# Local attention: the table of sines read from PSUM while queries and keys are turned, and one PSUM bank for both batches' turned queries

## The edit

After the norms of the first step ScalarE copies the table of sines to the fourth bank of batch 1, and VectorE reads it there in all 8 steps. That bank held batch 1's turned queries until now; both batches' turned queries now go to the fourth bank of batch 0 (`TQ`), so that TensorE, before it writes them in step u, waits until ScalarE has copied those of step u - 1. The unread matmuls always go to batch 0's banks. Nothing else changes.

```diff
+        tabS_psum = bank[1][3].rearrange("p (t a d) -> p t a d", t=NT, a=2)
+        TQ = bank[0][3]
...
+        tab_psum = sem("tab_psum")
@@ loc_pe @@
                 if t:
                     pe.wait_ge(qkT_sb[b], n)
+                if u:
+                    pe.wait_ge(qkT_sb[1 - b], NT * l + (u - 1) // B + 1)
                 pe.wait_ge(v_sb[b], n + 1)
 
                 for part in (rotA, rotB):
                     for c in range(NPAIR):
-                        te.matmul(bank[b][3][:, c * P:(c + 1) * P], part[b][:, 0, 2 * c:2 * c + 2, :], ident[:, :],
+                        te.matmul(TQ[:, c * P:(c + 1) * P], part[b][:, 0, 2 * c:2 * c + 2, :], ident[:, :],
...
-                        te.matmul(bank[b][0 if u + 2 == B * NT else 3][:, :], ones_sq[:, :], W["lLqkv"][:, l, 0:LHD],
+                        te.matmul(bank[0][0 if u + 2 == B * NT else 3][:, :], ones_sq[:, :], W["lLqkv"][:, l, 0:LHD],
@@ loc_act @@
             norms(0)
+            act.wait_ge(tab_ready, l + 1)
+            act.wait_ge(yT_sb[1], YT_AT.index(k) + 1)
+            sc.activation(tabS_psum, tabS, ACT.Copy).then_inc(tab_psum, 1)
             squares(1)
             norms(1)
...
-                sc.activation(qrT[b][:, :, t * P:(t + 1) * P], bank[b][3][:, :].rearrange("p (c q) -> p c q", c=NPAIR),
+                sc.activation(qrT[b][:, :, t * P:(t + 1) * P], TQ.rearrange("p (c q) -> p c q", c=NPAIR),
                               ACT.Copy)
@@ loc_dve @@
-            dve.wait_ge(tab_ready, l + 1)
+            dve.wait_ge(tab_psum, l + 1)
...
                     ins = v.tensor_tensor(rotB[b][:, :, :, h * H2:(h + 1) * H2],
                                           qn[b][:, :, :, (1 - h) * H2:(2 - h) * H2],
-                                          tabS[:, t, :, h * H2:(h + 1) * H2].rearrange("p a (u d) -> p a u d", u=1)
+                                          tabS_psum[:, t, :, h * H2:(h + 1) * H2].rearrange("p a (u d) -> p a u d", u=1)
                                           .to_broadcast([P, 2, LH, H2]), ALU.mult)
```

## What the kernel has to compute

```python
def rotate_half(x):
    x1, x2 = jnp.split(x, 2, axis=-1)
    return jnp.concatenate([-x2, x1], axis=-1)

def rotary_xpos(q, k):
    ...
    q = q * cos * scale + rotate_half(q) * sin * scale
    k = k * cos / scale + rotate_half(k) * sin / scale
    return (q, k)

def _layer(x, wqkv, qs, ksc, wo, lg, lb, w1, b1, w2, b2):
    h = shift_token(x)
    q, k, v = jnp.split(h @ wqkv, 3, axis=-1)
    ...
    q = l2norm(q) * qs
    k = l2norm(k) * ksc
    q, k = rotary_xpos(q, k)
    o = local_attention(q, k, v)
    x = x + o @ wo
    ...
```

## The kernel as it stood

| | before |
|---|---|
| time, median of 3 runs | 599.19 us (599.02 to 599.42) |
| the profiled execution: its own time | 598.61 us |
| the profiled execution: span of the trace | 596.8 us |
| TensorE (PE) busy | 524.8 us, 88% of the span |
| VectorE (DVE) busy | 386.7 us, 65% |
| ScalarE (ACT) busy | 260.0 us, 44% |
| GpSimd (POOL) busy | 130.4 us, 22% |
| product with the sines, DVE line 1932 | 32 instructions, 39.3 us, mean 1267 ns, idle before them 0.1 us |
| product with the cosines, POOL line 1624 | 32 instructions, 47.8 us, mean 1515 ns |

### Its profile

The page is one execution under the profiler, slowest core; times in us unless marked ns, Lnnn a source line. Parts: engine busy times, 40 slices in busy tenths (PEclk is TensorE's granted clock), DMA queues, the critical chain, the costliest instruction groups (busy, mean ns, idle before and its releaser), DMA issues. The chain is left out here.

```text
span 596.8 us, 9669 instructions
## 1 busy us (share of the span) xinstructions
PE 524.8 (88%) x3812; PEld 339.1 (57%) x3813; DVE 386.7 (65%) x891; ACT 260.0 (44%) x571; POOL 130.4 (22%) x153
## 2 busy tenths in 40 slices
PE   4899779666999999999989799988999799978897
PEld 3555357435555466666664456657764466667754
DVE  5687878798676855445685799635353499544452
ACT  2155574242245222222244464356642544476641
POOL 4721103100200100000150178810010177500010
PEclk9999879678999999999999999979999999999999
DMA  9400000000000000000420000500000000400000
GB/s 307 188 2 0 2 1 1 0 1 0 2 1 2 0 1 1 1 1 0 173 87 1 0 1 1 127 1 2 1 3 0 0 2 14 113 2 3 1 2 35
DMA packets 6087, 16.07 MB, mean 27 GB/s; under 512 B 2144, under 2 KB 3177, under 8 KB 5274
## 3 DMA queue, kind: packets, MB, share of 16 engines
q1 hardware_dynamic: 6042, 15.46, 8.1%
HBM read 11.20 MB, written 0.52 MB: 20 GB/s over the span
## 5 line engine op out<-in xcount | busy, mean ns | idle before, releaser
L393 POOL TENSOR_TENSOR rstd<-veps,neg_half 128x4 f32<-128x4 f32 x20 | 21.2, 1061 | 344.3 <-DVE veps L359 344.3
L1624 POOL TENSOR_TENSOR rotAbuf<-qnbuf,wdT_buf 128x512 f32<-128x512 f32 x32 | 47.8, 1515 | 40.7 <-issue 29.2
L1658 PE MATMUL bank<-late_buf,yT 128*128 128x512 f32 x96 | 44.7, 600 | 7.4 <-ACT yT L1794 4.4
L1512 ACT ACTIVATE big<-bank,w_mb 128x512 f32<-128x512 f32 x32 | 22.0, 687 | 59.5 <-PE bank L1452 59.5
L1572 DVE SCALAR_TENSOR_TENSOR big<-bank,w_mb,big 128x512 f32<-128x512 f32 x32 | 24.0, 750 | 31.4 <-ACT big L1512 31.4
L1861 ACT ACTIVATE prT<-bank,mx 128x128 f32<-128x128 f32 x128 | 34.6, 394 | 12.7 <-DVE mx L1948 12.7
L1932 DVE TENSOR_TENSOR rotBbuf<-qnbuf,wtmp 128x512 f32<-128x512 f32 x32 | 39.3, 1267 | 0.1
L1948 DVE TENSOR_REDUCE mx<-bank 128x4 f32<-128x512 f32 x32 | 20.6, 686 | 28.6 <-PE bank L1720 28.6
L767 DVE TENSOR_REDUCE qnbuf<-bank 128x8 f32<-128x616 f32 (+1 forms) x36 | 35.4, 1012 | 3.3 <-PE bank L563 2.6
L1489 PEld LDWEIGHTS bank<-late_buf,big 128*128 128x128 f32 x256 | 30.6, 192 | 6.6 <-issue 6.5
L1451 PE MATMUL bank<-yT,late_buf 128*128 128x512 f32 x64 | 33.1, 599 | 0.0
(11 more groups left out here) (305 smaller groups left out, 1157.2 us busy)
## 6 DMA issues: line engine op xcount, KB each, us to landing
late_buf<-in_mL SPq DMA_DIRECT2D x3, 1024.0 KB
big<-big SPq DMA_DIRECT2D x4, 520.0 KB, 5.7
big<-big SPq DMA_DIRECT2D x4, 390.0 KB, 3.9
late_buf<-in_lLqkv SPq DMA_DIRECT2D x1, 1536.0 KB, 6.7
w_keys<-in_keys SPq DMA_DIRECT2D x1, 979.5 KB
w_query<-in_query SPq DMA_DIRECT2D x1, 768.0 KB, 6.4
late_buf<-in_lLw SPq DMA_DIRECT2D x1, 682.0 KB, 8.6
X<-in_x SPq DMA_DIRECT2D x2, 256.0 KB, 5.0
```

Source lines behind the costliest of these rows:

```text
L1624: gp.tensor_tensor(rotA[b][:, a, :, :], qn[b][:, a, :, :], tabC[:, t, a:a + 1, :].to_broadcast([P, LH, LD]), ALU.mult)\
L1658: ins = te.matmul(bank[b][j][:, :], yT[b][:, t * P:(t + 1) * P], W["lLqkv"][:, l, j * LHD:(j + 1) * LHD], start=True, stop=True)
```

## On the chip

Run time went down by 1.0%.

| | before | after |
|---|---|---|
| time, median | 599.31 us (599.02 to 599.75, 4 runs) | 593.19 us (592.26 to 593.68, 4 runs) |
| ratio to before | | 0.9895, 95% interval 0.9878 to 0.9913 |
| the profiled execution: time, span | 598.61, 596.8 us | 592.26, 590.5 us |
| VectorE busy | 386.7 us | 373.3 us |
| GpSimd busy | 130.4 us | 122.5 us |

The kernel is faster by 6.1 us. Time is now compared from the start of one step's first TensorE matmul (the first of the eight with the cosine part of the queries) to that of another.

What follows compares the result with a forecast made beforehand. VectorE bounds the turning steps at 5.27 us, then TensorE at 4.80. Steps 0 to 5 gain 4.7 us in both layers, with step 0 6.1 us, less some 0.3 us for copy and bank: 593.4 us, range 591.9 to 596.3.

Steps and rivals of the forecast that it cites:

- The main cause: Turning steps: VectorE's sine pair is long beside GpSimd's products on SBUF; table in PSUM takes it from 2.54 to about 1.35 us.
- That VectorE set the step before: Turning steps before the change: VectorE is busy through nearly all of a step's 5.27 us and sets the pace.
- That TensorE would take over at 4.80 us: Steps 0 to 5: TensorE then sets the pace, each step gains 0.47 us, not 1.2; 2.35 us a layer.
- The first step of each layer: Step 0: a shorter sine product gains perhaps 0.2 us in the first layer, some 1.2 us in the second.
- The step that failed: ScalarE's copy of the sine table and the shared bank's wait: some 0.3 us taken off the gain for both.
- VectorE's new step: Turning steps after the change: VectorE's own step would be near 4.1 us.

## Looking back

### Why the prediction was right in its size and cause, and which terms were off

The measured gain is 6.1 us (599.31 to 593.19 us), and 593.4 us were predicted. Each of the two local-attention stages (layers) turns queries and keys in 8 overlapping steps, 0 to 7; the change acts there. Steps are measured from the start of one's first TensorE matmul to that of another.

**The main cause** is that VectorE's sine products no longer wait for GpSimd's cosine products. In the kernel before they run at the same time and take turns. The instructions one by one, before the change, from the timeline:

```profile
354.38 1.27 POOL L1624 TENSOR_TENSOR rotAbuf<-qnbuf,wdT_buf 128x512 f32<-128x512 f32 x1 [0.36 <-DVE qnbuf L1917]
```
```profile
355.35 0.86 DVE L1932 TENSOR_TENSOR rotBbuf<-qnbuf,wtmp 128x512 f32<-128x512 f32 x1
```
```profile
355.62 1.72 POOL L1624 TENSOR_TENSOR rotAbuf<-qnbuf,wdT_buf 128x512 f32<-128x512 f32 x1
356.13 1.76 DVE L1932 TENSOR_TENSOR rotBbuf<-qnbuf,wtmp 128x512 f32<-128x512 f32 x1
```

Read them as a queue. GpSimd's first ends at 355.65, and VectorE's first, begun at 355.35, ends 0.56 us after that. GpSimd's second has 1.27 us of work and ends at 357.34, so it did it from 356.07 on, when VectorE's first was about through. VectorE's second ends at 357.89, 0.55 us after GpSimd's. These numbers fit engines that take turns, each standing until the other is all but through, and not two that run at half speed side by side: GpSimd's first kept its 1.27 us although VectorE had begun, and VectorE's two need 0.56 and 0.55 us more behind GpSimd, where one takes 0.68 us alone. This is what the Trainium skill says in "SBUF — State Buffer", section "SBUF: two separate sides": a VectorE operation with two SBUF inputs and a GpSimd operation that reads SBUF need one port pair, and "the other fully blocks". The trace agrees with the turns, with the numbers above, save that some 0.13 us of a blocked instruction overlap. With one operand in PSUM the pair takes 1.27 us, and all 32 products 675 to 689 ns, beside GpSimd or not; the prediction had 1.35 us for the pair, from the normalisation's 1.29. With the sines read from SBUF again, and all else of the change kept, the kernel took 599.41 us, no different from before (ratio 1.0005, 0.9980 to 1.0029). With the sines in SBUF and GpSimd's product cut to an eighth it took 592.9 us (ratio 0.9901, 0.9879 to 0.9923), as fast as the change. So the conflict between the two products is the cause, shown from both sides. That it lies in a port is the Trainium skill's account; the runs show the turns.

**That VectorE set the step before** held. It had work in nearly all of its 5.27 us. With eight matmuls (0.89 us) left out of each of TensorE's steps in the kernel before, steps 0 to 5 took 26.40 us, against 26.38 with them.

**That TensorE would take over at 4.80 us**, and a step would gain 0.47 us of the 1.2 or so saved on VectorE, held: middle steps take 4.80 us, and five intervals gave 2.32 and 2.44 us in the two layers where 2.35 each were predicted. The same eight matmuls left out of the changed kernel brought its steps to 4.23 us. The pair in fact saved 1.27 us, and the other 0.8 us became idle time and waits on VectorE.

**The first step of each layer** gained 0.25 and 1.32 us where 0.2 and 1.2 were predicted. In the second layer TensorE had waited 1.69 us for the sine product and waits 0.38 now.

**The step that failed** is the deduction of some 0.3 us for the copy and the shared bank. It measured as 0.0: with copy and shared bank kept and only the sines read from SBUF again, every stretch of steps was as long as before. The copy (0.58 us on ScalarE) does push the squares of step 1 back in the second layer, but VectorE is busy with the normalisation of step 0 until then, and starts its sum of them 3.21 us after the first sum, 3.20 before. The wait for the shared bank ends some 3.5 us after the start of the step before, while TensorE is busy with that step for 4.80. Steps 5 to 7 gave 0.15 us that the prediction had at nothing. With the 0.17 us that the first steps and the 0.06 that steps 0 to 5 gave above their terms, the sum of steps is 6.5 us, against 5.8 predicted.

**VectorE's new step** was put too low, at 4.1 us, though nothing in the forecast hung on it. With the eight matmuls left out of the changed kernel VectorE runs without idling, and its step is 4.22 us: 5.27 less the 1.27 saved is 4.00, and a small instruction of the normalisation, 0.16 us before, takes 0.38 there, because it now meets GpSimd (below).

**What the sum left out** is TensorE's clock in the stages behind. In the scores of the first layer its dip to 1.2 GHz got shorter (1.49 us gained up to the second layer), and the second layer got a dip that it had not had (1.60 us lost). These dips do not follow the change: with the sines read from SBUF again, and steps as slow as before, the dips were those of the changed kernel, and with GpSimd's product cut, and steps as fast, they were those of the kernel before. That they cancel in the two traces was not foreseen, and another run need not show it. The two traces differ by 6.3 us and the medians by 6.1, with single runs spread over 0.7 and 1.4 us. That 593.4 us came within 0.2 us of the median is thus in part luck: the terms were 0.7 us short, and the clock and the spread of the runs hid most of that.

### What to carry to other kernels

Where VectorE and GpSimd work on SBUF side by side, compare the shortest and the longest time of one VectorE instruction with two SBUF inputs: 678 against 1762 ns for one shape pointed to the conflict here, and cutting GpSimd's product short confirmed it. One operand in PSUM took it away at the price of one copy, because a bank could be freed. Then read the gain from the engine that takes over: here 1.27 us saved in a step was worth 0.47, and a row in the same trace, of steps where the other engine already ran without a wait, gave that number before anything was built. And compare gains of 1 or 2 us stretch by stretch: a clock dip in a stage that the change does not touch was worth as much.

### What the runs showed that was not expected

The change made a new conflict. VectorE now gets to the next normalisation while GpSimd still multiplies by the cosines or already adds the key halves, and the first instruction there, which clamps 16 numbers a partition and reads a single tensor in SBUF, stands until GpSimd is through. The longest case, beside the addition, in the timeline after:

```profile
355.74 1.26 POOL L1633 TENSOR_TENSOR rotAbuf<-rotAbuf,rotBbuf 128x512 f32<-128x512 f32 x1
355.77 1.26 DVE L1921 TENSOR_SCALAR rs<-ssc 128x16 f32<-128x16 f32 x1 [0.38 <-ACT ssc L1827]
357.06 0.26 DVE L1922 RECIPROCAL rs<-rs 128x16 f32<-128x16 f32 x1
```

That instruction by its own view, before and then after:

```profile
L1912 DVE TENSOR_SCALAR rs<-ssc x16: 160/161/174, 341.8 to 510.0; 128x16 f32<-128x16 f32 x16
```
```profile
L1921 DVE TENSOR_SCALAR rs<-ssc x16: 166/378/1258, 341.8 to 500.8; 128x16 f32<-128x16 f32 x16
```

Ten of the 16 now take over 300 ns. Six of these take 0.34 to 0.43 us and end with GpSimd's cosine product, and four take 0.94 to 1.26 us and end with its addition. With the sines read from SBUF again all 16 are back at 159 to 175 ns. It costs nothing here, because TensorE sets the step. With TensorE's eight matmuls left out it is on the path that sets the pace, and costs 0.22 us of each 4.22. The square sums (1.21 us, one large SBUF input) are not lengthened beside GpSimd in either kernel. The Trainium skill, "SBUF — State Buffer", section "SBUF: two separate sides", names VectorE operations in a 2-port mode among those that take part in the lock; the clamp's 1258 ns agree with that, though no run here tells which mode it ran in.
